# Edge pass: weights and attention row in PSUM, local numbers broadcast by DMA, four score buffers, later weighting and scatter products

**Profile.** How to read it: one execution, slowest core, us unless ns; L and a number is a source line. 1 busy time by engine, 2 the same in 40 slices (tenths; PEclk the granted TensorE clock), 3 DMA queues, 4 the chain that set the end, 5 groups by cost and what they waited for, 6 DMA issues and landing times. The chain is left out here.

```text
span 2177.4 us, 41065 instructions
## 1 busy us (share of the span) xinstructions
PE 1813.9 (83%) x9699; PEld 1470.2 (68%) x9700; DVE 1517.3 (70%) x2834; ACT 1079.7 (50%) x2788; POOL 1410.2 (65%) x1370
## 2 busy tenths in 40 slices
PE   0089569998999999999999999899668799999960
PEld 0068357776767767777677767676467699999960
DVE  2966468888888888888788877888687543433325
ACT  0011247666766667666666766676552123233320
POOL 0557677777777777777777777777063555555520
PEclk9999799999999999999999999999956899999985
DMA  4267566666666666666666666666091222222219
GB/s 159 36 212 259 164 181 195 199 180 184 192 179 192 183 181 193 182 193 185 192 180 191 191 181 186 180 197 188 14 346 44 66 70 70 70 71 72 69 54 338
DMA packets 207958, 349.38 MB, mean 160 GB/s; under 512 B 46825, under 2 KB 106097, under 8 KB 207617
## 3 DMA queue, kind: packets, MB, share of 16 engines
q0 software_dynamic: 53760, 150.08, 24.8%
q1 hardware_dynamic: 133096, 177.36, 24.7%
q10 hardware_dynamic: 20936, 20.41, 2.7%
HBM read 292.88 MB, written 56.04 MB: 160 GB/s over the span
## 5 line engine op out<-in xcount | busy, mean ns | idle before, releaser
L733 POOL DMA_INDIRECT rows<-left_rows,idx x896 | 1016.3, 1134 | 279.8 <-issue 263.4
L1055 PE MATMUL p_row<-rights,hotT 128*128 128x256 f32 x1792 | 512.3, 368 | 76.3 <-issue 40.8
L1057 PE MATMUL p_row<-rows,ident 128*128 128x256 f32 x1792 | 539.1, 382 | 0.0
L1123 PE MATMUL p_gain<-W,hots 128*128 128x264 f32 x1792 | 496.1, 401 | 51.4 <-DVE W L895 50.3
L958 ACT ACTIVATE L<-p_row 128x512 f32<-128x512 f32 x448 | 266.9, 596 | 382.5 <-PE p_row L1057 374.6
L1055 PEld LDWEIGHTS p_row<-rights,hotT 128*128 128x128 f32 x1792 | 327.1, 192 | 173.5 <-issue 79.2
L1123 PEld LDWEIGHTS p_gain<-W,hots 128*128 128x128 f32 x1792 | 324.7, 191 | 138.2 <-issue 74.0
L805 DVE TENSOR_TENSOR L<-L,attb 128x1024 f32<-128x1024 f32 x224 | 272.2, 1215 | 60.3 <-issue 36.2
L1015 ACT ACTIVATE far<-iota_row,dl 128x128 f32<-128x128 f32 x896 | 304.9, 392 | 0.0
L895 DVE TENSOR_TENSOR W<-rows,weights 128x1024 f32<-128x1024 f32 x224 | 273.9, 1223 | 26.8 <-ACT weights L1008 23.3
L923 DVE TENSOR_TENSOR acc<-acc,p_gain 128x264 f32 x448 | 189.4, 423 | 143.3 <-PE p_gain L1123 124.2
(11 more groups left out here) (250 smaller groups left out, 1825.6 us busy)
## 6 DMA issues: line engine op xcount, KB each, us to landing
rights<-right_rows SPq DMA_DIRECT2D x448, 256.0 KB
rows<-left_rows,idx POOLq DMA_INDIRECT x896
right_rows<-p_parts SPq DMA_DIRECT2D x50, 256.0 KB, 2.0
c_rows<-results SPq DMA_DIRECT2D x12, 1024.0 KB, 13.4
w<-in_L_ffn_W SPq DMA_DIRECT2D x16, 512.0 KB, 6.4
left_rows<-p_y SPq DMA_DIRECT2D x50, 132.0 KB, 1.8
kept_rows<-X ACTq DMA_DIRECT2D x50, 128.0 KB, 1.9
X<-kept_rows SPq DMA_DIRECT2D x7, 896.0 KB, 10.0
```

The costliest lines, as they stand in the source:

```text
L733: nc.gpsimd.indirect_dma_start(out=rows[:, g.slot(RINGS), n, :], out_offset=None, in_=d["left"][:, :], in_offset=bass.IndirectOffsetOnAxis ...
L1055: nc.tensor.matmul(to, hotT[:, g.slot(2), i, :], rights[:, g.slot(2), n, part * D:(part + 1) * D], start=(part == 0), stop=False)
L1057: last = nc.tensor.matmul(to, s["ident"][:, :], rows[:, g.slot(RINGS), i, 0:D], start=False, stop=True)
L1123: last = nc.tensor.matmul(p_gain[:, n, 0:D + H], hots[:, g.slot(2), i, :], W[:, g.slot(2), i, :, :].rearrange("p h c -> p (h c)"), start=( ...
```

**Timings so far.**

- median of 3 runs: 2173.49 us
- profiled execution, its own time: 2179.18 us
- span in the profile: 2177.4 us
- busy over the span: PE, DVE, POOL, ACT: 1813.9, 1517.3, 1410.2, 1079.7 us
- gathers of the edge pass, POOL, 896: 1016.3 us busy, 1134 ns each
- granted TensorE clock, mean over the span: 0.948
- HBM traffic over the span: 160 GB/s

**Task.**

```python
def gnn(x, src, dst, w):
    x_l = (x @ W_l + b_l).reshape(n, H, C)
    x_r = (x @ W_r + b_r).reshape(n, H, C)
    x_j = x_l[src]
    g = leaky_relu(x_r[dst] + x_j, 0.2)
    alpha = einsum('ehc,hc->eh', g, att) + log(w)[:, None]
    amax = segment_max(alpha, dst)
    ex = exp(alpha - amax[dst])
    denom = segment_sum(ex, dst)
    alpha = ex / (denom[dst] + 1e-16)
    return segment_sum(x_j * alpha[..., None], dst).reshape(n, H * C) + bias

x = x + gnn(layernorm(x), src, dst, w)
x = x + experts(layernorm(x))
```

**Patch.** The `weights` that VectorE multiplies the rows by, and the attention row, are read from a new PSUM tile `p_weights` (two banks, one for each parity of the chunk); ScalarE takes the exponential twice, once into the SBUF tile and once into this one, and the attention row is read from the bank that is not being written. The local numbers are no longer spread over the partitions by a TensorE product of squares: each row is stored once, a DMA broadcasts two groups of it to all 128 partitions, and ScalarE makes the one-hot matrix in two steps, the absolute distance (`part`) and then the rectifier. The tiles `p_local` and `p_mark` leave PSUM; the marks of a chunk are spread in three products in three successive groups, and ScalarE copies each to SBUF. The score buffer `L` has four slots instead of two. Weighting is placed 11 groups behind instead of 10, the scatter products 14 instead of 12, and ScalarE's one-hot stage stands ahead of the first two `measure` stages.

```diff
-            local=dram("item_locals", (KINDS * QI * P, P), BF16),
+            local=dram("item_locals", (QI * P, P), BF16),
...
-                step = Chain(pool, squaring)
                 pool.wait_ge(local_done, 1)
-                step(nc.gpsimd.tensor_copy(local16[:, 0, :, :], local[:, :, :]))
-                step(nc.gpsimd.tensor_copy(rounded[:, :, :], local16[:, 0, :, :]))
-                step(nc.gpsimd.tensor_tensor(squared[:, :, :], rounded[:, :, :], rounded[:, :, :], ALU.mult))
-                step(nc.gpsimd.tensor_copy(local16[:, 1, :, :], squared[:, :, :]))
-                nc.gpsimd.tensor_tensor(local16[:, 2, :, :], squared[:, :, :], local16[:, 1, :, :],
-                                        ALU.subtract).then_inc(local_kept, 1)
+                nc.gpsimd.tensor_copy(local16[:, :, :], local[:, :, :]).then_inc(local_kept, 1)
...
-WEIGH, SUM = 10, 12
+WEIGH, SUM = 11, 14
+APART = 4
...
-        locals_ = sb("locals", [KINDS * TURN, 2, G * P], BF16)
+        locals_ = sb("locals", [P, 4, G * P], BF16)
+        apart = sb("apart", [P, G * P])
         hotT = sb("hotT", [P, 2, G, P], F32R)
-        L = sb("L", [P, 2, G, H, C + 1])
+        L = sb("L", [P, APART, G, H, C + 1])
...
+        M = sb("M", [P, 2, SPAN])
...
-        p_local = pb("p_local", [P, G * P])
-        p_mark = pb("p_mark", [P, 2, SPAN])
-        A, p_breaks = p_turn[:, 0:SPAN], p_back[:, SPAN:2 * SPAN]
+        p_weights = pb("p_weights", [P, 2, 512])
+        A, p_marks = p_turn[:, 0:SPAN], p_back[:, SPAN:2 * SPAN]
...
                 def load_locals(g):
-                    if g.c % TURN == 0:
+                    if g.c % 2 == 0:
+                        r = g.slot(4)
+                        wait(sp, parted, g.n - 2)
+                        sp.dma_start(locals_[:, r:r + 2, :].rearrange("p a e -> p (a e)"),
+                                     flat_locals[bass.ds(g.n * (G * P), 2 * G * P)].partition_broadcast(P)
+                                     ).then_inc(locals_in[r // 2], 16)
+
+                def load_chunk(g):
+                    if closes(g):
                         k = g.turn(TURN)
                         r = parity(g)
-                        wait(sp, locals_spread, g.n - TURN)
-                        for kind in range(KINDS):
-                            sp.dma_start(locals_[kind * TURN:(kind + 1) * TURN, r, :],
-                                         flat_locals[kind * QI * P * P:(kind + 1) * QI * P * P][bass.ds(k * (CHUNK * P), CHUNK * P)]
-                                         .rearrange("(g e) -> g e", g=TURN)).then_inc(locals_in[r], 16)
-
-                def load_chunk(g):
-                    if closes(g):
-                        k = g.turn(TURN)
-                        r = parity(g)
-                        wait(sp, marks_spread, k - 1)
+                        wait(sp, marks_spread, MARKS * (k - 1))
...
-                pipeline(sp, GROUPS, [(1, load_rights), (TURN, load_locals), (4, load_chunk)], 2 * TURN)
+                pipeline(sp, GROUPS, [(1, load_rights), (4, load_locals), (6, load_chunk)], 2 * TURN)
...
+                nc.vector.tensor_copy(p_weights[:, :, SPAN:SPAN + D], attb[:, :].unsqueeze(1).to_broadcast([P, 2, D])).then_inc(matched, 1)
...
-                    own = L[:, g.slot(2), :, :, 0:C].rearrange("p n h c -> p n h c")
-                    nc.vector.tensor_tensor(own, own, attb[:, :].rearrange("p (h c) -> p h c", c=C).unsqueeze(1)
+                    own = L[:, g.slot(APART), :, :, 0:C].rearrange("p n h c -> p n h c")
+                    clear_of = 1 if TURN - 1 <= g.c % (2 * TURN) < 2 * TURN - 1 else 0
+                    nc.vector.tensor_tensor(own, own, p_weights[:, clear_of, SPAN:SPAN + D].rearrange("p (h c) -> p h c", c=C).unsqueeze(1)
                                             .to_broadcast([P, G, H, C]), ALU.mult).then_inc(scaled, 1)
 
                 def put_linear(g):
-                    wait(v, scored, g.n - 1)
-                    nc.vector.tensor_tensor(L[:, g.slot(2), :, :, C:C + 1].rearrange("p n h a -> p n (h a)"),
+                    wait(v, scored, g.n - APART + 1)
+                    nc.vector.tensor_tensor(L[:, g.slot(APART), :, :, C:C + 1].rearrange("p n h a -> p n (h a)"),
...
-                        wait(v, marks_spread, k + 1)
-                        nc.vector.scalar_tensor_tensor(K[:, :], p_mark[:, 0, :], carry[:, 0:1], F[:, 1, :],
+                        wait(v, marks_kept, MARKS * k + 2)
+                        nc.vector.scalar_tensor_tensor(K[:, :], M[:, 0, :], carry[:, 0:1], F[:, 1, :],
...
-                        nc.vector.scalar_tensor_tensor(K[:, :], p_mark[:, 1, :], carry[:, 1:2], K[:, :],
+                        wait(v, marks_kept, MARKS * g.turn(TURN) + 3)
+                        nc.vector.scalar_tensor_tensor(K[:, :], M[:, 1, :], carry[:, 1:2], K[:, :],
...
-                        weights[:, parity(g), at:at + G, :].unsqueeze(3).to_broadcast([P, G, H, C]),
+                        p_weights[:, parity(g), at * H:(at + G) * H].rearrange("p (n h) -> p n h", h=H)
+                        .unsqueeze(3).to_broadcast([P, G, H, C]),
...
-                        wait(act, scored, g.n - 1)
-                        nc.scalar.activation(L[:, g.slot(2), PAIR * n:PAIR * (n + 1), :, 0:C].rearrange("p n h c -> p (n h) c"),
+                        wait(act, scored, g.n - APART + 1)
+                        nc.scalar.activation(L[:, g.slot(APART), PAIR * n:PAIR * (n + 1), :, 0:C].rearrange("p n h c -> p (n h) c"),
                                              p_row[:, n, :].rearrange("p (m c) -> p m c", c=C), ACT.Relu,
                                              scale=1.0 - SLOPE).then_inc(rectified, 1)
                     return stage
 
+                def part(g):
+                    wait(act, locals_in[g.slot(4) // 2], (g.turn(4) + 1) * 16)
+                    wait(act, hot, g.n)
+                    nc.scalar.activation(apart[:, :], locals_[:, g.slot(4), :], ACT.Abs, bias=s["iota_column"][:, 0:1],
+                                         scale=-1.0).then_inc(parted, 1)
+
                 def one_hot(g):
-                    wait(act, locals_spread, g.n + 1)
+                    wait(act, parted, g.n + 1)
                     wait(act, summed, 2 * g.n - 2)
-                    nc.scalar.activation(hotT[:, g.slot(2), :, :].rearrange("p n e -> p (n e)"), p_local[:, :],
-                                         ACT.Relu, bias=above[:, 0:1]).then_inc(hot, 1)
-
-                def keep_breaks(g):
-                    if closes(g):
-                        k = g.turn(TURN)
-                        wait(act, marks_spread, k + 1)
-                        wait(act, swept, 2 * k)
-                        nc.scalar.activation(R[:, 0:SPAN], p_breaks, ACT.Copy).then_inc(breaks_kept, 1)
+                    nc.scalar.activation(hotT[:, g.slot(2), :, :].rearrange("p n e -> p (n e)"), apart[:, :],
+                                         ACT.Relu, bias=unit[:, 0:1], scale=-1.0).then_inc(hot, 1)
+
+                def keep_mark(i):
+                    def stage(g):
+                        if g.c % TURN == 5 + i:
+                            k = g.turn(TURN)
+                            wait(act, marks_spread, MARKS * k + i + 1)
+                            if i == 0:
+                                wait(act, swept, 2 * k)
+                            else:
+                                wait(act, peaked, 2 * k)
+                            to = R[:, 0:SPAN] if i == 0 else M[:, i - 1, :]
+                            nc.scalar.activation(to, p_marks, ACT.Copy).then_inc(marks_kept, 1)
+                    return stage
...
-                        nc.scalar.activation(weights[:, parity(g), :, :].rearrange("p (b u) h -> p u b h", u=2),
-                                             p_back[:, 0:SPAN].rearrange("p (u b h) -> p u b h", u=2, h=H),
+                        raised = p_back[:, 0:SPAN].rearrange("p (u b h) -> p u b h", u=2, h=H)
+                        nc.scalar.activation(weights[:, parity(g), :, :].rearrange("p (b u) h -> p u b h", u=2), raised, ACT.Exp)
+                        nc.scalar.activation(p_weights[:, parity(g), 0:SPAN].rearrange("p (b u h) -> p u b h", u=2, h=H), raised,
                                              ACT.Exp).then_inc(kept, 1)
...
-                pipeline(act, GROUPS, [(-1, keep_breaks), (0, rectify(0)), (late, measure(0)), (late, measure(1)),
-                                       (1, one_hot), (-4, exp_drop), (-3, mark_first), (0, rectify(1)), (-4, exp_weights),
-                                       (late, measure(2)), (late, measure(3)), (-4, lower), (late, mark)], 2 * TURN)
+                pipeline(act, GROUPS, [(-1, keep_mark(0)), (-1, keep_mark(1)), (-1, keep_mark(2)), (1, part), (0, rectify(0)),
+                                       (1, one_hot), (late, measure(0)), (late, measure(1)), (-4, exp_drop), (-3, mark_first),
```

(94 more changed lines are left out.)

**Predicted.** The prediction took GpSimd's gathers, stretched by VectorE, to bound the edge pass at 5.76 us a group. Saving 103 us over 224 groups and some 4 us in preparation gave 2173 - 107 = 2066 us, range 2015 to 2130 us.

**After the run.** Run time went down by 6.0%.

The changed kernel takes 2047.04 us (2044.28 to 2047.25, 4 runs) against 2174.89 us before: a ratio of 0.9395, 95% interval 0.937 to 0.9419. Its profiled span is 2045.2 us against 2177.4 us, 132.2 us less.

A forecast was written before the change was run, and what follows sets the result against it.

The forecast's parts named there:

- The gathers set the pace: Edge pass: GpSimd's four gathers, 1.44 us each with issue, need 5.74 us of the 5.76 us a group takes.
- A gather beside a multiplication with two SBUF operands is stretched: Edge pass: a gather takes 1.66 us beside VectorE's weighting with two SBUF operands, 0.95 us beside the reduction with one.
- 5.0 us a group for GpSimd afterwards: Edge pass: gathers stay near 0.95 us, 1.25 us with issue, so GpSimd alone is no longer the limit.
- TensorE comes to 5.0 or 5.1 us a group: Edge pass: TensorE loses the spreading product, 0.38 us a group, partly hidden; about 5.0 to 5.1 us stay of 5.33.
- ScalarE comes to 4.75 us: Edge pass: ScalarE gains the distance step, about 0.67 us, and some copies, rising from 3.95 to about 4.75 us a group.
- Waits make it 5.3 us a group: Edge pass: engines at 4.8 to 5.1 us plus waits between them give 5.3 us a group, 103 us less over 224.
- The later placing and the four buffers take up jitter: Edge pass: later placing and four score buffers absorb jitter; no size was given.
- The broadcast traffic fits: Edge pass: extra broadcasts raise a DMA share of 0.63 and should still fit; no size of the rise was given.
- The shorter preparation of the local numbers on GpSimd: Preparation of local numbers on GpSimd: gets shorter and saves some 4 us.
- It ends slower if ScalarE's longer order and gathers delayed by broadcasts hold TensorE back: Edge pass, slower case: a group takes 5.9 us, the kernel 2205 us; chance of slower by over 1%: 0.06.

**Why the prediction was right.**

The kernel got 128 us faster, 2175 to 2047 us, and the prediction had 107 us less, 2066 us, within 2015 to 2130. The main cause of the measured outcome is that VectorE's two wide multiplications no longer read two operands from SBUF and so no longer hold up GpSimd's indirect gathers. With both operands put back in SBUF, and everything else of the change kept, the kernel took 2179 us, a ratio of 1.002 (0.9999 to 1.0041) to the kernel before; the mean gather, in 400 to 1400 us, went from 950 back to 1123 ns. The whole gain needs the rest of the change too, as the last lines of this section say.

Point by point:

- *The gathers set the pace: four of 1.44 us in a group of 5.76 us.* True as far as it goes. With a quarter of the gathers left out, the kernel before took 2133 us, 44 us less. But the prediction read the room below the gathers from busy time, TensorE at 5.33 us a group. That run shows that the old structure stood at 5.63 us a group in 400 to 1400 us, with TensorE busy for 5.30 and waiting for weighted rows. Here the wait between two engines was part of the limit.
- *A gather beside a multiplication with two SBUF operands is stretched, one beside the reduction is not.* Shown. With only the weighting's operand in SBUF the gather takes 1048 ns and the kernel 2096 us, with only the scaling's 1062 ns and 2116 us, with neither 950 ns and 2047 us. With both operands in SBUF, all 327 gathers of 1000 us that start 0.05 to 1.0 us into such a multiplication end 0.81 to 0.93 us after it, wherever they started; those with neither multiplication beside them take 0.95 us on average. The Trainium skill, page "SBUF — State Buffer", section "Who interferes with whom", says that a VectorE instruction with two SBUF inputs contends with a GpSimd instruction that reads SBUF; its section "SBUF: two separate sides" adds that whichever of the two starts first holds the shared pair of ports and the other blocks fully. The trace of that run agrees where the multiplication starts first: a gather that started 0.19 us into the weighting took 1.86 us and ended 0.82 us after it. Where the gather starts first, the trace of the kernel before differs: the 113 multiplications that begin beside a running gather in its 400 to 1400 us still take 1.20 to 1.23 us, as without one.
- *5.0 us a group for GpSimd afterwards, so that it stops being the limit by itself.* Measured 950 ns and 0.30 us of issue, four times: 5.0 us, in a group of 5.19 us. GpSimd now waits as well, for up to 3.1 us at a time, where its longest idle time before was 0.3 us.
- *TensorE comes to 5.0 or 5.1 us a group, as part of the dropped product was hidden.* Measured 4.96 us (956 us for 192.6 groups), just under that: its busy time fell by 0.37 us a group, nearly the product's whole 0.38. The time fell by less. Putting back a product of the dropped one's width cost 28 us, a third of what its 384 ns in the row would give over 224 groups.
- *ScalarE comes to 4.75 us.* Measured 4.58 us; the distance step took 708 ns, the estimate was 0.67 us, and the whole rise, 0.63 us, is below the step's own row. VectorE stayed at 4.76 us.
- *Waits make it 5.3 us a group.* This is the term that was mis-sized: a group takes 5.19 us. TensorE waits for a product's inputs only 44 us in the 1000 us (the idle time before its matmul rows). 0.11 us over 224 groups is 25 us, which covers the miss of 19 us; the stretch behind the last gather, 3.5 us longer in the profiled runs, gives a part back.
- *The later placing and the four buffers take up jitter.* The prediction gave them no price. Undone together they cost 45 us, and TensorE's wait for the weighted rows rises from 2.7 to 56 us in 1000. They are worth that only because the gathers no longer hold the pass: with both operands in SBUF they were in place and the kernel took 2179 us, with gathers that never idled for more than 0.3 us.
- *The broadcast traffic fits.* The DMA share of the stretch rose from 0.63 to 0.78, and TensorE's wait for gathered rows there, 21 us before, is gone.
- *The shorter preparation of the local numbers on GpSimd gives some 4 us.* The number came out, with some luck. The first gather of the pass starts 3.9 us earlier, but 2.5 us of that are there before GpSimd comes to the local numbers (its first indirect DMA starts at 66.6 us against 69.1). At the first instruction of GpSimd behind them the lead is 5.5 us (114.8 against 120.3), and 1.6 us of it are lost by the start of the pass. What gave the first 2.5 us was not measured.
- *It ends slower if ScalarE's longer order and gathers delayed by broadcasts hold TensorE back.* It did not. TensorE's wait for the one-hot matrix rose from 2.8 us in 1100 to 20 us in 1000, but no wait for gathered rows is left there.

So there were two limits close together: the stretched gathers, and TensorE's work with its waits for VectorE. The kernel before with fewer gathers, which lifts only the first, gained 44 us; the changed kernel with both operands in SBUF, which lifts only the second, gained nothing. The 128 us need both.

**What to carry to other kernels.**

When GpSimd issues indirect gathers one after another without waiting, look at the spread of their durations and at what VectorE runs beside the long ones. If it is an instruction with two SBUF operands, try moving the small, repeated operand to PSUM: here that freed the gathers at no cost in VectorE's own time (1213 against 1223 ns). It cost ScalarE a second exponential of 0.40 us in eight groups, and two banks of PSUM. Before pricing the removal of a bottleneck, find the next limit by a run that takes the bottleneck away in the old structure: busy time put it at 5.33 us a group here, the run at 5.63 us. A part that changes nothing while another limit holds, as deeper buffers did here, can be worth 45 us once that limit is gone, so parts of such a change should be judged together.

**What the runs showed of the hardware.**

It matters which of the two starts first, the gather or the multiplication with two SBUF operands. In the kernel before, in order of time (start, duration):

```profile
1001.79 0.96 POOL L733 DMA_INDIRECT rows<-left_rows,idx  x1 [0.30 <-issue]
1001.88 1.20 DVE L895 TENSOR_TENSOR W<-rows,weights 128x1024 f32<-128x1024 f32 x1
...
1007.40 1.22 DVE L895 TENSOR_TENSOR W<-rows,weights 128x1024 f32<-128x1024 f32 x1 [0.87 <-ACT weights L1008]
1008.32 1.13 POOL L733 DMA_INDIRECT rows<-left_rows,idx  x1 [0.30 <-issue]
```

The gather that starts 0.09 us ahead of the weighting keeps its 0.96 us though it runs beside it. The one that starts 0.92 us into it ends at 9.45, 0.83 us after the weighting's end. In 400 to 1400 us of that trace 113 gathers start ahead of a multiplication that begins beside them. 100 of them take 0.95 to 0.97 us; the other 13, up to 1.20 us, start during a scan on VectorE. The longest gather of the stretch, started just inside the weighting, takes 2.01 us, so one multiplication costs a gather up to 1.06 us. The loss falls on GpSimd alone here: the 113 multiplications take 1.20 to 1.23 us, and the weighting's mean is 1220 ns with both operands in SBUF and 1213 ns with one in PSUM, in the same kernel otherwise.

Starting first is not always enough. At the start of the pass three gathers of the kernel before take 3.75 us. The first starts at 253.12 us, 0.41 us into a memset of 2.26 us on VectorE and 1.76 us ahead of the scaling that follows the memset at once, and ends 0.83 us after that scaling. A gather at 263.82 us starts just as far into such a memset, with the next scaling only at 269.45 us, and takes 0.95 us; but so does one at 258.43 us, 0.33 us into a memset that a scaling does follow at once. After the change no gather of the pass takes more than 1.30 us. What decides stays open.

Not expected either: one short product put back on TensorE, 384 ns in its row, lengthened a group by only 0.125 us.
